# Cross-attention on eight cores: two score steps in two passes, branches and an activation table placed elsewhere

**Profiler page.** One profiled execution on the slowest core, in us unless ns is written; L12 is line 12 of the kernel. 1 busy time (PEld: TensorE's weight loads), 2 busy tenths in 40 slices (PEclk: granted clock), 3 DMA queues, 4 the chain that ended last, 5 costly groups with the idle time before them and its releaser, 6 DMA issues.

```text
span 64.8 us, 1252 instructions; the slowest of 8 cores (63.1 to 64.8 us)
## 1 busy us (share of the span) xinstructions
PE 51.8 (80%) x404; PEld 26.1 (40%) x404; DVE 36.2 (56%) x90; ACT 36.3 (56%) x46; POOL 3.4 (5%) x10
## 2 busy tenths in 40 slices
PE   0899989998998889888898888989999399991000
PEld 0327635644445546545123332133333269980000
DVE  2000023679487289877899710069988878278400
ACT  2600205439779999999999999998000001942000
POOL 4200000000000000000000000000000000084000
PEclk9999999999999999999999999999999999999955
DMA  0699998940000000000000000000000000000720
GB/s 0 161 302 183 186 145 142 278 185 0 0 0 0 10 0 5 0 0 0 0 0 5 0 0 5 10 5 5 0 0 0 0 10 0 0 10 18 235 77 9
DMA packets 2011, 3.22 MB, mean 50 GB/s; under 512 B 208, under 2 KB 976, under 8 KB 2000
## 3 DMA queue, kind: packets, MB, share of 16 engines
q1 hardware_dynamic: 1856, 2.96, 19.0%
q10 hardware_dynamic: 144, 0.13, 0.6%
HBM read 2.56 MB, written 0.52 MB: 48 GB/s over the span
## 4 chain that ended last, share of the span: by engine, by line
PE 39%; ACT 20%; DVE 16%; issue 15%; DVEq 2%; POOL 1%; POOLq 0%; ACTq 0%
PE scores L293 19%; ACT probs L460 18%; PE pv L232 8%; PE pv L349 6%; PE pv L311 5%; DVE turned L599 3%; DVE gained L671 2%; ACT L429 2%; DVE x_low L582 2%; DVE x_high L576 2%; DVE context L610 1%; DVE contextT L617 1%; PE scores L332 1%; DVE result L680 1%; POOL rstd L761 1%
## 5 line engine op out<-in xcount | busy, mean ns | idle before, releaser
L460 ACT ACTIVATE probs<-scores 128x1024 f32<-128x1024 f32 (+1 forms) x34 | 31.3, 973 | 6.1 <-PE scores L293 5.4
L311 PE MATMUL pv<-probs,v_ones 128*32 128x512 f32 (+1 forms) x160 | 15.4, 512 | 1.3 <-DVE turned L599 1.3
L232 PE MATMUL pv<-inputs 128*128 128x256 f32 (+1 forms) x40 | 10.0, 380 | 0.0
L232 PEld LDWEIGHTS pv<-inputs 128*128 128x128 f32 x40 | 6.8, 203 | 4.7 <-issue 4.2
L293 PE MATMUL scores<-q_high,k_parts 32*128 32x512 f32 x48 | 6.1, 489 | 2.6 <-ACT probs L460 2.6
L311 PEld LDWEIGHTS pv<-probs,v_ones 128*32 128x32 f32 x160 | 4.6, 109 | 8.8 <-issue 7.9
L481 DVE TENSOR_SCALAR k_rows<-pv,inputs 128x128 f32<-128x128 f32 (+2 forms) x4 | 1.9, 484 | 9.0 <-PE pv L232 9.0
L429 ACT ACT_TABLE_LOAD x1 | 1.3, 1283 | 9.7 <-PE scores L340 9.7
L293 PEld LDWEIGHTS scores<-q_high,k_parts 32*128 32x128 f32 x48 | 2.6, 181 | 9.1 <-issue 9.1
L293 PE MATMUL scores<-q_rows,k_rows 16*128 16x512 f32 (+1 forms) x40 | 4.8, 551 | 0.9 <-ACT probs L460 0.4
L293 PE MATMUL scores<-q_low,k_parts 16*128 16x512 f32 x48 | 5.2, 393 | 0.0
(11 more groups left out here) (57 smaller groups left out, 53.4 us busy)
## 6 DMA issues: line engine op xcount, KB each, us to landing
inputs<-packed SPq DMA_DIRECT2D x5, 256.0 KB, 8.4
inputs<-packed SPq DMA_DIRECT2D x1, 388.0 KB, 3.8
inputs<-packed SPq DMA_DIRECT2D x1, 324.0 KB, 7.8
vectors<-vectors_in SPq DMA_DIRECT2D x1, 256.0 KB, 7.7
out<-result SPq DMA_DIRECT2D x1, 256.0 KB, 2.8
inputs<-packed SPq DMA_DIRECT2D x1, 128.0 KB, 7.9
vectors<-vectors_in SPq DMA_DIRECT2D x1, 128.0 KB, 8.7
out<-result ACTq DMA_DIRECT2D x1, 128.0 KB, 2.5
```

The source lines that it names most:

```text
L232: last = nc.tensor.matmul(bank, w[:, c], source[:, c], start=c == 0, stop=c == C - 1)
L311: last = nc.tensor.matmul(context_bank(g, q0, q1)[LANES * j:LANES * (j + 1)], v_ones[:, kt, GROUP * g + j, :], probs[:, n % PROBS, j, q0:q ...
L460: nc.scalar.activation(to, of, ACT.Exp, scale=SCORE_SCALE).then_inc(probs_ready, 1)
```

**Starting point.**

| what | value |
|---|---|
| median of 3 runs | 66.46 us (66.05 to 73.72) |
| the profiled execution | 66.46 us, span of its slowest core 64.8 us |
| spans of the 8 cores | 63.1 to 64.8 us |
| granted TensorE clock of the 8 cores | 0.972 to 0.992 of full |
| TensorE matmuls busy | 51.8 us (80%) |
| ScalarE busy | 36.3 us (56%) |
| VectorE busy | 36.2 us (56%) |
| chain that ended last | TensorE 39%, ScalarE 20%, VectorE 16%, issue 15% |

**Task.**

```python
Q = (query @ Wq.T + bq).reshape(B, Sq, 16, 16).transpose(0, 2, 1, 3)
K = (key_value @ Wk.T + bk).reshape(B, Skv, 16, 16).transpose(0, 2, 1, 3)
V = (key_value @ Wv.T + bv).reshape(B, Skv, 16, 16).transpose(0, 2, 1, 3)
scores = jnp.einsum('bhqd,bhkd->bhqk', Q, K) / np.sqrt(16)
attn = jax.nn.softmax(scores, axis=-1)
context = jnp.einsum('bhqk,bhkd->bhqd', attn, V)
context = context.transpose(0, 2, 1, 3).reshape(B, Sq, 256)
x = context @ W_o.T + b_o + query
mu = jnp.mean(x, axis=-1, keepdims=True)
var = jnp.mean(jnp.square(x - mu), axis=-1, keepdims=True)
return (x - mu) / jnp.sqrt(var + LN_EPS) * ln_gamma + ln_beta
```

**Modification.** Group 0 gets parts as well, and its third and fourth step (keys 256 to 511) are multiplied in two passes; the keys' parts of group 0 are made for these 256 keys alone. The bias of the second half of the first block's queries and that of its last 256 keys are added by ScalarE instead of VectorE, after units 0 and 1. VectorE makes the parts of group 0 ahead of those of group 1. VectorE's divisions, turns and layer norm stand once, ahead of its branch; its branch follows the layer norm and skips the general path. ScalarE brings the table of Square at the beginning of either arm. TensorE's general path is a block of its own, reached by a branch whose place is marked ahead in the loop. In the general path a negation and a copy go from VectorE to ScalarE.

```diff
-        k_parts = sb("k_parts", [P, GROUPS - 1, S], F32R)
-        q_high, q_low = sb("q_high", [P, GROUPS - 1, S], F32R), sb("q_low", [P, GROUPS - 1, S], F32R)
+        k_parts = sb("k_parts", [P, GROUPS, S], F32R)
+        q_high, q_low = sb("q_high", [P, GROUPS, S], F32R), sb("q_low", [P, GROUPS, S], F32R)
...
-        def head_terms(g, j):
+        def head_terms(g, j, kt):
...
-            if g == 0:
+            if g == 0 and kt < 2:
                 return ((k_rows[upper, 0], q_rows[upper, 0]),)
-            return (k_parts[rows, g - 1], q_high[rows, g - 1]), (k_parts[upper, g - 1], q_low[upper, g - 1])
+            return (k_parts[rows, g], q_high[rows, g]), (k_parts[upper, g], q_low[upper, g])
...
-                if n < 3 and half != 1:
+                if n < 2 and half != 1:
                     pe.wait_ge(k_biased[n], 1)
                 if n == 0:
                     pe.wait_ge(q_biased[half], 1)
-                elif g and kt == 0:
-                    pe.wait_ge(q_spread, g)
-                    pe.wait_ge(k_spread, g)
+                elif n == 2 or g and kt == 0:
+                    pe.wait_ge(q_spread, g + 1)
+                    pe.wait_ge(k_spread, g + 1)
...
-                terms = 2 if g else 1
+                terms = 1 if n < 2 else 2
...
+            far = pe.mark_branch_hint_location()
             for n in range(7):
                 score(10 + n)
                 attend(n)
...
-            with pe.If(flag == 0):
+
+            pe.br_ne(flag, 0, "pe_done", "pe_general").branch_hint(far)
+            with nc.body("pe_general", valid_engines=[mybir.EngineType.PE]):
...
+                pe.br("pe_done")
+            nc.switch_bb("pe_done")
...
+                if u == 0:
+                    act.wait_ge(q_projected[Q0_SECOND], 1)
+                    biased(q_rows[:, 0, HALF:S], q0_banks[1], Q0).then_inc(q_biased[Q0_SECOND], 1)
+                elif u == 1:
+                    act.wait_ge(k_projected[K0_REST], 1)
+                    biased(k_rows[:, 0, K0_SPANS[K0_REST]], k0_banks[K0_REST], K0).then_inc(k_biased[K0_REST], 1)
...
+            def bring_table():
+
+                nc.scalar.activation(spare[:], minus_half[:], ACT.Square)
...
             with act.Else():
-                mean_squares(0)
-                store(0)
+                bring_table()
+                finish(0)
...
             first_block_keys(K0_FIRST)
-            second_half_queries()
             first_block_keys(K0_SECOND)
+            double_queries(0)
+            part_queries(0)
+            spread_keys(0)
             double_queries(1)
-            first_block_keys(K0_REST)
             part_queries(1)
             spread_keys(1)
             second_block_queries()
...
-
+            normalize_group(0, 0)
+            split_x()
+            begin_output(0, (0, 1))
+            normalize_group(0, 1)
+            begin_output(0, (2, 3))
+            turn_back(0, 0)
+            split_context(0)
+            normalize_group(0, 2)
+            normalize_last(0, 0)
             dve.wait_ge(bound_known, 1)
             flag = dve.value_load(bounded[0:1, 0:1])
+            normalize_last(0, 1)
+            layer_norm()
             with dve.If(flag == 0):
-                divide_groups()
                 i = 0
...
-                finish(1)
-            with dve.Else():
-                divide_groups()
+                normalize_last(1, 0)
+                normalize_last(1, 1)
+                layer_norm_again()
```

More of the change, by code:

```diff
@@ L282, in score @@
                     pe.wait_ge(q_biased[half], 1)
-                elif g and kt == 0:
-                    pe.wait_ge(q_spread, g)
-                    pe.wait_ge(k_spread, g)
+                elif n == 2 or g and kt == 0:
+                    pe.wait_ge(q_spread, g + 1)
+                    pe.wait_ge(k_spread, g + 1)
                 if u >= 1:
                     pe.wait_ge(probs_ready, 2 * u - 1)
-                terms = 2 if g else 1
+                terms = 1 if n < 2 else 2
                 for i in range(terms):
                     for j in range(GROUP):
-                        keys, queries = head_terms(g, j)[i]
+                        keys, queries = head_terms(g, j, kt)[i]
                         last = nc.tensor.matmul(score_bank(u, j)[:, 0:q1 - q0], keys[:, kt * P:(kt + 1) * P],
@@ L377, in _ @@
                 attend(n)
-            for half in range(2):
-                for n in range(STEPS - T, STEPS):
-                    attend(n, half)
+            for n in range(STEPS - T, STEPS):
+                attend(n, 0)
+            for n in range(STEPS - T, STEPS):
+                attend(n, 1)
             pe.wait_ge(x_split, 1)
@@ L397, in _ @@
                         for t in range(T):
-                            terms = head_terms(g, j)
+                            terms = head_terms(g, j, 0)
                             for n, (keys, queries) in enumerate(terms):
@@ L441, in _, with biased @@
             act.wait_ge(qk_bias_loaded, 16)
+            def biased(rows, bank, n):
+                return nc.scalar.activation(rows, bank, ACT.Identity, bias=qk_bias[:, n:n + 1])
             act.wait_ge(q_projected[Q0_FIRST], 1)
-            nc.scalar.activation(q_rows[:, 0, 0:HALF], q0_banks[0], ACT.Identity,
-                                 bias=qk_bias[:, Q0:Q0 + 1]).then_inc(q_biased[Q0_FIRST], 1)
+            biased(q_rows[:, 0, 0:HALF], q0_banks[0], Q0).then_inc(q_biased[Q0_FIRST], 1)
             for u, (n, half) in enumerate(UNITS):
@@ L460, in _, with finish @@
                     nc.scalar.activation(to, of, ACT.Exp, scale=SCORE_SCALE).then_inc(probs_ready, 1)
+                if u == 0:
[4 more added lines that the diff above has]
+                    biased(k_rows[:, 0, K0_SPANS[K0_REST]], k0_banks[K0_REST], K0).then_inc(k_biased[K0_REST], 1)
+            def finish(run):
+                mean_squares(run)
+                store(run)
+            def bring_table():
+                nc.scalar.activation(spare[:], minus_half[:], ACT.Square)
             act.wait_ge(bound_known, 1)
@@ L464, in _ @@
             with act.If(flag == 0):
-                mean_squares(0)
-                store(0)
+                bring_table()
+                finish(0)
                 for i in range(HEADS):
+                    act.wait_ge(row_max_ready, i + 1)
+                    nc.scalar.activation(minus_max[:], row_max[:], ACT.Identity, scale=-SCORE_SCALE).then_inc(minus_max_ready, 1)
                     act.wait_ge(minus_max_ready, i + 1)
@@ L471, in _ @@
                                              bias=minus_max[:, t:t + 1]).then_inc(row_probs_ready, 1)
-                mean_squares(1)
-                store(1)
+                    act.wait_ge(row_turned, i + 1)
+                    if i:
+                        act.wait_ge(row_used, i)
+                    nc.scalar.activation(row_probsT[:], row_banks, ACT.Identity).then_inc(row_copied, 1)
+                finish(1)
             with act.Else():
-                mean_squares(0)
-                store(0)
+                bring_table()
+                finish(0)
         @block.vector
@@ L487, in first_block_keys @@
                 add_bias(k_rows[:, 0, K0_SPANS[i]], k0_banks[i], K0).then_inc(k_biased[i], 1)
-            def second_half_queries():
-                dve.wait_ge(q_projected[Q0_SECOND], 1)
-                add_bias(q_rows[:, 0, HALF:S], q0_banks[1], Q0).then_inc(q_biased[Q0_SECOND], 1)
             def second_block_queries():
@@ L502, in lanes, with spread_span @@
                 return [DK * (g % 2) + i % DK for i in range(LANES)]
+            def spread_span(g):
+                return slice(HALF if g == 0 else 0, S)
             def double_keys(g):
-                b = g // 2
+                b, span = g // 2, spread_span(g)
                 for i in (K1_WHOLE,) if b else (K0_FIRST, K0_SECOND, K0_REST):
                     dve.wait_ge(k_biased[i], 1)
-                if g > 1:
-                    dve.wait_ge(k_spread, g - 1)
-                nc.vector.stream_shuffle(k_twice[:], k_rows[:, b], lanes(g)).then_inc(k_doubled, 1)
+                if g:
+                    dve.wait_ge(k_spread, g)
+                nc.vector.stream_shuffle(k_twice[:, span], k_rows[:, b, span], lanes(g)).then_inc(k_doubled, 1)
             def mask_keys(g):
-                dve.wait_ge(k_doubled, g)
-                nc.vector.tensor_scalar(k_lower[:], k_twice[:], qk_bias[:, LOWER:LOWER + 1], None,
+                span = spread_span(g)
+                dve.wait_ge(k_doubled, g + 1)
+                nc.vector.tensor_scalar(k_lower[:, span], k_twice[:, span], qk_bias[:, LOWER:LOWER + 1], None,
                                         ALU.mult).then_inc(k_masked, 1)
             def part_keys(g):
-                dve.wait_ge(k_masked, g)
-                nc.vector.tensor_tensor(k_parts[:, g - 1], k_twice[:], k_lower[:].bitcast(F32),
+                span = spread_span(g)
+                dve.wait_ge(k_masked, g + 1)
```

(28 more changed lines are left out.)

**Outcome.** Change in run time: -5.6%.

The kernel after the change takes 62.66 us (median of 4 runs, 62.63 to 62.88), against 66.48 us before: ratio 0.944, 95% interval 0.9387 to 0.9492, so 3.8 us less. The forecast was 64.1 us with a range down to 63.2: the direction was right, the size was 1.4 us short. One of the four runs before (73.72 us), and one of those with the hint alone further down (66.94 us), fell in the chip's slower state and are left out of the ratios.

The account below looks back on a forecast made before the run. ScalarE's exponentials set the pace from 14 us, TensorE's attention steps the end after the last score. Front 0.6, TensorE's wait 1.28 and Square's table 0.55 sum to 2.4 us off 66.46: 64.1 us, range 63.2 to 65.3.

Parts of the forecast that it names:

- The step that failed: At the end: VectorE's branch runs beside the stores' landing of 2.5 to 2.8 us, TensorE's ends before; neither costs time.
- VectorE's own branch after the last scale: At the end: 3 us of it were to run beside the stores' landing of 2.5 to 2.8 us, without showing.
- VectorE's stall: Behind VectorE's flag: 3.74 us idle while branching; divisions ahead of the branch start as banks fill, removing TensorE's 1.28 us wait.
- TensorE's wait for group 2: Before the last half of attention: 1.28 us standing still, to go as group 2 is turned at about 49 us.
- TensorE's stretch: After the last score: TensorE's attention steps set the end, held up by nothing else once the 1.28 us go.
- The front: Exponentials from 14 us: two units made two-pass, worth up to 0.9 us, less 0.3 given back; 0.6 us net.
- The two gaps of 0.45 us: At the fp32 units: ScalarE's waits ahead of its fourth and fifth unit; two-pass units save up to 0.9 us.
- the two bias additions: At the front: ScalarE's new additions of 0.47 us fall into its gaps of 1.53 and 1.06 us.
- Group 1's parts: At the front: VectorE has them at 19.6 us, wanted at about 19.4; gives 0.3 us back.
- The table of Square: At the output tiles: loading it early removes 1.28 us there, and 0.55 us from VectorE's last scale.

**Why the prediction was right in its direction and too small in its size.**

**The main cause of the 3.8 us: two branches no longer bring in code at a bad moment.** VectorE's branch had stopped VectorE for so long that TensorE waited 1.28 us for it; without that the kernel is 1.2 to 1.4 us faster. TensorE's branch had put a packet of code among the output's stores; without that it is 1.4 to 1.5 us faster. The first had been forecast, with a reason that was half right; the second had been ruled out. The other two parts of the change gave 0.3 to 0.4 and about 0.5 us.

**The step that failed: "VectorE's branch now comes after its last scale, where 3 us of it run beside the stores' 2.5 to 2.8 us of landing, and TensorE's, hinted, ends before; neither should show."** It looked only at when the branching engine is finished, and took the stores' landing as a constant. It was not: the last store, which is the one that counts, took 3.5 us in the slowest core of the kernel before, and 2.5 to 2.8 were the earlier two. TensorE stood 3.7 us at its branch there, until 60.3 us, long before the end at 64.8, so the wait itself cost nothing. But at 61.0 us a packet of code of some 16 KB started, kept one of the 16 DMA engines for 2.0 us in the middle of the output's stores, and the stores' share on that engine came late: from 63.0 us on, as the packet ends, a trail of 11 GB/s, and a last store of 2.8 to 3.5 us over the cores instead of 1.7 to 1.9. The hint alone, put on the kernel before, brought 66.5 to 65.1 us with the last scale at its old time; taken out of the changed kernel alone, it brought 62.66 to 64.13. In both the last scale hardly moved, and the time from it to the end was 2.65 to 2.68 us with the hint and 3.99 to 4.01 us without. The Trainium skill (DMA: Bandwidth & Descriptors, section Queues, rings and completion order) has each DMA engine take turns between its queues by the packet; that a large packet of one queue delays the small ones of another on the same engine goes with it, and the trail that starts where the packet ends agrees.

VectorE's own branch after the last scale didn't take the 3 us that the forecast gave it. It began at 58.4 us and VectorE was through to its closing drain at 58.7. That it didn't show is in part luck: with the front of the kernel put back as before, and the same branch over the same arm at the end, a packet of 8 KB started 1.1 to 1.3 us behind it in every core, and the last store took 2.1 to 2.8 us.

**VectorE's stall: the size held, the reason was only half right.** The forecast took 1.28 us for TensorE's wait for group 2, since VectorE stood 3.74 us behind its flag, and put the gain down to the divisions being ahead of the branch. The wait is gone, and it did come from the stall: in the mean over the cores it was 1.2 us, and TensorE's stretch from the last exponential to the last attention step fell by 1.4 us. But with the branch put back ahead of the divisions the kernel took 62.70 us, nothing more, as VectorE then stood for 1.31 us only, which its slack ahead of group 1 (1.80 us) took up. With the negation and the copy of each head put back in the general path as well, code that isn't run, the stall was 3.61 us, TensorE waited 1.1 us, and the kernel took 63.93 us. So the shorter arm under the branch is enough. Whether the later branch would have been enough with the long arm was not run. The Trainium skill (Runtime: NRT & Kernel Launch, section Instruction fetch mechanics) has a taken branch wait for a fetch where its target is outside the current window; that a longer arm brings the wait back goes with this, and where the edge lies no run here was made to find.

**The front (two more score steps in two passes, biases on ScalarE): 0.6 us forecast, 0.3 to 0.4 measured.** The two gaps of 0.45 us ahead of ScalarE's fourth and fifth unit closed as forecast, and the two bias additions fell into ScalarE's gaps. Group 1's parts, forecast to be 0.3 us late, were ready at 19.7 us, before the score at 19.95. The backlog showed later: VectorE made the first tile's values 0.3 us later, TensorE waited 0.60 us for them at 25.29, and ScalarE 0.44 at 27.16. Two gaps less one would be 0.46 us; from its first to its last exponential ScalarE took 0.38 us less than before in the mean over the cores, and with the front undone the last scale came 0.34 us later. That kernel was 0.98 us slower in all; the other part lay in the stores, where it had the packet of code.

**The table of Square: 0.55 us forecast, 0.50 at the last scale and 0.37 in the time.** With the table loaded at the first tile again the kernel took 63.03 us. From TensorE's last matmul to the last scale it is 1.36 us with the early table and 1.93 with the late one, as before the change. The term was right: with the late table ScalarE catches up, and VectorE's chain of gains and scales doesn't wholly.

Together, up to the last scale 2.4 us were forecast and 2.33 measured. That these agree so well is partly luck, as the front was put too high and TensorE's stretch a little too low. The 1.34 us behind the last scale are the missing part.

**What to carry to other kernels.**

A runtime branch can cost time at three places: in the engine that takes it, in whoever waits for that engine, and in transfers that share a DMA engine with a packet of its code, even one that starts after the branch is over; look for instruction packets in the DMA queues around the final stores even when the branching engine is long done. Mark such a branch early, which was worth 1.4 us here, and keep the arm that is jumped over short, as code that is never run had a price of 1.2 us. A branch moved behind the last work is not free for that: its code can meet the stores. Don't take a transfer's landing time as a constant when something that shares its engines moves.

**What the runs showed of the hardware that was not expected.**

- A packet of 16 KB of code took 0.9 to 2.0 us beside the stores over the cores of the two kernels without the hint, and the last 128 KB store took 2.7 to 3.7 us with it and 1.7 to 2.0 in the kernels without any such packet. It started 0.7 to 1.5 us after TensorE's branch was over.
- A packet of 8 KB of code beside the stores took 0.7 to 1.5 us, and the last store 2.1 to 2.8.
- A branch of TensorE took 3.3 to 3.7 us without a hint and 0.39 to 0.48 us with one placed 26 to 28 us earlier; the hint's own instruction took 45 to 50 ns.
- VectorE's branch instruction took 72 ns in the record whether the engine then stood for 0.6 or for 3 us: the stall is only seen as idle time ahead of the next instruction, and the view of waits put it down to a TensorE matmul that had been done for long.
